# VectorE's side work in an attention pipeline cut into pieces between the row maxima, and the middle bf16 parts moved from ScalarE to GpSimd

## The chip, the core and the metric

The kernel runs on one core of a Trainium2 chip. The metric is the time of one execution on the device in microseconds (us). TensorE is PE in the profile, VectorE is DVE, ScalarE is ACT, GpSimd is POOL, and SP issues most of the DMAs.

## What is computed

Eight sequences of 512 tokens with 128 features go through a tower of convolutions, then attention, then a layer of experts. The change touches attention and the routing that is interleaved with it:

```python
q1, k1, q2, k2, v = heads(x @ Q1_w.T), heads(x @ K1_w.T + K1_b), ...      # 8 heads of 16
a1 = softmax(einsum('bhqd,bhkd->bhqk', q1, k1) / scale)
a2 = softmax(einsum('bhqd,bhkd->bhqk', q2, k2) / scale)
o = einsum('bhqk,bhkd->bhqd', a1 - lam * a2, v)
h = h + group_norm(o) @ out_w.T + out_b
router_logits = layernorm(h) @ router_w.T + bias       # 64 experts
topk_p, topk_i = top_k(softmax(router_logits), 6)      # each token goes to 6 experts, in slots by rank
```

## The kernel before

Three stages follow each other: the tower (to about 420 us), attention with routing (to about 1045 us), and the experts. The attention stage is a pipeline in program order. Sequence `b` is one unit of work, and it is split into 4 groups (2 heads and 2 maps each), a group into 16 units. Every engine runs the same nest: `for t in range(B + 2)`, `for g in range(4)`, `for u in range(16)`; this text writes (g, u) for a place in it. In one step (t, g) five things of different age are under way:

- M: the scores of group (t, g), only for their row maxima. PE writes a 128x512 score tile into one of three banks (`ps_m`), and DVE takes the negated maximum of each row (`nm`). PE may be at most three tiles ahead of DVE.
- X: two groups back, the scores again with the maxima added in as extra rows. PE writes `ps_e` (two banks), ACT takes the exponential (`ex`), and after each four of them PE multiplies by the values (`ps_o`, "pv").
- F: the front of sequence t+1: copy, layer norm (DVE `fstats`, `fmv`; POOL `frstd`, `ztok`), then four projections at (1,1), (1,9), (1,12) and (2,4). Each projection is split into three bf16 parts: high, middle and low.
- T: the tail of sequence t-1: group norm (DVE `gmv`, `gv`, `gvar`; POOL `grs`; DVE `gsc` and `gbi` at (3,9)), output projection, `h2c` at (3,14), its statistics `tstats` and `tmv`, and on POOL `trstd` and the normalised rows `R`.
- R: the routing of sequence t-2: logits, top 8, softmax, mask `M`, ranks on PE, slots, and the index tile `sidx`. POOL then sends the 24 slices of `R` to the experts' buffers with one indirect DMA each ("scatter"): 4 and then 6 of them in g 2, 5 and 4 in g 3, and the last 5 in g 0 of the next t. Only six of the eight sequences are sent in this way.

Every engine works through its list in order, so a wait of one item holds up all that stands behind it. One bank, `psC`, serves the projections, the transposes and the routing in turn, and the next projection waits until ACT has read the one before.

The split of projection j is a chain over two engines. ACT's `split` writes the value in f32 (`q32`) and the high part. POOL's `take_rest` forms `rest = q32 - high`. ACT's `middle` writes bf16 `rest` into `parts`, at (1,5), (1,12), (2,1) and (2,8). POOL's `low` forms `rest - middle`. `q32` is a single buffer, so `split` of j+1 waits for `take_rest` of j.

DVE's `step` puts all other work of DVE into the gaps between two maxima, where a whole piece of it (`output`, `stats`, `split_rows`, a routing stage) stands behind one maximum.

Of the kernel before, what the change touches and what calls it, by code (L numbers as in the profile page):

```python
# [10 lines left out]
ALU = mybir.AluOpType  # L11
# [3 lines left out]
P = 128  # L15
B, S, D = 8, 512, 128
# [457 lines left out]
def attention(nc, io, X, H2, Z2, picks, picked, dram, consts, consts_in, passed, over):  # L474
# [7 lines left out]
    with ExitStack() as ctx:  # L482
# [23 lines left out]
        q32 = sb("q32", [P, S])  # L506
# [369 lines left out]
        def _(act):  # L876
# [21 lines left out]
            def split(b, j):  # L898
# [3 lines left out]
                if not (isinstance(n, int) and n == 0):  # L902
                    act.wait_ge(rest_ready, n)
# [4 lines left out]
                act.activation(q32[:], psC[:], f, **bias)  # L908
# [25 lines left out]
            def step(t, g, par):  # L934
                xn_, xb, xg, xf = at(t, g, 2)
                pn, pb, pg, pf = at(t, g, 3)
                for u in range(UNITS):
# [16 lines left out]
                    if has(t, g, "F"):  # L954
# [25 lines left out]
                    if has(t, g, "R"):  # L980
# [5 lines left out]
                        if (g, u) == (0, 13):  # L986
                            act.wait_ge(shifted_ready, b + 1)
                            act.activation(prob[:], prob[:], ACT.Exp).then_inc(prob_exp, 1)
# [4 lines left out]
        def _(pool):  # L993
# [29 lines left out]
            def take_rest(b, j):  # L1023

                pool.wait_ge(hi_ready, 4 * b + j + 1).then_inc(pool_passed, 1)
                pool.wait_ge(parts_ready, 4 * b + j).then_inc(pool_passed, 1)
                pool.tensor_tensor(rest[:], q32[:], parts[:, j % 2, PLACE[j % 2][0], :], ALU.subtract).then_inc(rest_ready, 1)
# [16 lines left out]
            def keep_picks(b):  # L1044
# [6 lines left out]
                else:  # L1051
                    pool.wait_ge(rows_out, b + 1).then_inc(pool_passed, 1)
# [24 lines left out]
            def step(t, g, par):  # L1077
# [9 lines left out]
                if g == 1:  # L1087
                    if earlier and routed_to_slots(t - 3):
                        pool.wait_ge(scattered, 16 * QT * TOPK * (t - 2)).then_inc(pool_passed, 1)
                        pool.memset(freed[:], 0.0).then_inc(rows_free, 1)  # L1090
                    if F:
                        take_rest(t + 1, 0)
                        low(t + 1, 0)
                        take_rest(t + 1, 1)
                        low(t + 1, 1)
                        take_rest(t + 1, 2)
                cuts = (0, 4, 10, 15, 19)
                sent = routed and routed_to_slots(t - 2)
                if g == 2:
                    if F:  # L1100
                        low(t + 1, 2)
                    if sent:
                        scatter(t - 2, par, *cuts[0:2])
                    if F:
                        take_rest(t + 1, 3)
                        low(t + 1, 3)
# [26 lines left out]
        def _(dve):  # L1133
# [15 lines left out]
            def stats(b):  # L1149
                dve.wait_ge(htok_ready, b + 1)  # L1150
                for q in range(QT):
                    last = dve.bn_stats(fstats[:, q, :], htok[:, q, :])
                last.then_inc(f_stats, 1)
# [720 lines left out]
```

## Time and profile before

| | us |
|---|---|
| median of 3 runs | 1461.46 (1460.9 to 1462.15) |
| the profiled execution's own time | 1464.46 |
| its span, first to last instruction | 1462.4 |
| busy in the span: PE, DVE | 1319.9, 1008.6 |
| busy in the span: ACT, POOL | 694.9, 534.6 |

The own time holds the span and 2.1 us around it. A busy share over the whole span says little here, because the three stages have different limits; the rows further down are taken stretch by stretch inside attention.

### The profile page before, as it was taken

To read this page: it belongs to the slowest core of one execution; us is meant where nothing else is said; L and a number is where in the kernel's file an instruction comes from. 1 tells how busy PE (TensorE), PEld (TensorE's weight loads), DVE (VectorE), ACT (ScalarE), POOL (GpSimd) and SP (SyncE) were. 2 spreads that over 40 slices of the span, in tenths; PEclk is the share of its full clock that TensorE was granted. 3 is DMA by queue.
4 is the path that set the end of the run, shared out by engine and by line. 5 is a ranking of instruction groups with operands and counts; after the bars stand their busy time and mean duration, and the time that the engine had idled before them with its cause. 6 is when DMAs were issued, how large, how long until landed. Compare 5 with 4: busy or idle time off the path is not lost. (4 is left out here: it accounts for less than half of the span.)

```text
span 1462.4 us, 26367 instructions
## 1 busy us (share of the span) xinstructions
PE 1319.9 (90%) x8628; PEld 816.9 (56%) x8628; DVE 1008.6 (69%) x2231; ACT 694.9 (48%) x1330; POOL 534.6 (37%) x607
## 2 busy tenths in 40 slices
PE   5999999999993799889898889897499999999995
PEld 5999999999991233333333333232255665444442
DVE  6566666666661788989788888884267775577775
ACT  3433443344333377767676767666244444222221
POOL 2211121112103312476767576644100000377774
PEclk9999999999995799999999999999599999999998
DMA  7960000000003334150514243200278888567798
GB/s 218 405 248 2 0 0 0 0 0 0 0 1 97 80 86 102 43 154 33 143 50 116 61 97 90 65 10 6 99 273 281 286 284 275 173 189 188 184 180 98
DMA packets 98283, 168.78 MB, mean 115 GB/s; under 512 B 18607, under 2 KB 59958, under 8 KB 94998
## 3 DMA queue, kind: packets, MB, share of 16 engines
q1 hardware_dynamic: 88982, 152.17, 33.4%
q0 software_dynamic: 9216, 15.58, 6.8%
q8 instruction: 41, 0.67, 0.2%
q14 instruction: 44, 0.36, 0.1%
HBM read 95.97 MB, written 74.97 MB: 117 GB/s over the span
## 5 line engine op out<-in xcount | busy, mean ns | idle before, releaser
L1206 DVE TENSOR_REDUCE nm<-ps_m 128x1 f32<-128x512 f32 x512 | 328.3, 681 | 69.5 <-PE ps_m L763 67.3
L946 ACT ACTIVATE ex<-ps_e 128x512 f32<-128x512 f32 x512 | 288.2, 597 | 112.9 <-PE ps_e L778 110.4
L763 PE MATMUL ps_m<-stack 96*128 96x512 bf16 x512 | 200.0, 396 | 41.5 <-DVE nm L1206 29.5
L1788 POOL DMA_INDIRECT got<-expert_out,idx x144 | 141.0, 979 | 260.2 <-DMA expert_out<-yt 216.7
L778 PE MATMUL ps_e<-stack 98*128 98x512 bf16 x512 | 196.2, 385 | 14.5 <-ACT ex L946 11.9
L209 PE MATMUL y<-conv_w,X 128*128 (+1 forms) x1536 | 183.1, 276 | 0.0
L209 PE MATMUL y<-conv_w,hidden 128*128 (+1 forms) x1536 | 182.0, 275 | 0.0
L161 POOL TENSOR_TENSOR X<-X,gb 128x512 f32<-128x512 f32 x64 | 66.4, 1038 | 306.0 <-PE y L209 306.0
L209 PEld LDWEIGHTS y<-conv_w,X 128*128 128x128 f32 x1536 | 178.0, 193 | 0.0
L209 PEld LDWEIGHTS y<-conv_w,hidden 128*128 128x128 f32 x1536 | 176.6, 192 | 0.0
L1073 POOL DMA_INDIRECT dispatched<-R,sidx x144 | 142.2, 987 | 55.6 <-issue 48.1
L763 PEld LDWEIGHTS ps_m<-stack 96*128 96x128 bf16 x512 | 51.8, 102 | 192.0 <-DVE nm L1206 146.0
L368 DVE TENSOR_REDUCE sumsq<-sq 128x4 f32<-128x512 f32 x128 | 87.8, 686 | 98.1 <-ACT sq L268 98.1
L268 ACT ACTIVATE sq<-y 128x512 f32<-128x512 f32 x128 | 76.4, 597 | 143.1 <-PE y L209 143.1
L750 PE MATMUL ps_o<-ex,Vx 128*32 128x512 f32 x1024 | 138.5, 612 | 4.2 <-ACT OT L952 3.4
L1647 ACT ACTIVATE act_g<-pg 128x512 f32<-128x512 f32 x66 | 39.4, 597 | 132.6 <-PE pg L1565 132.6
L778 PEld LDWEIGHTS ps_e<-stack 98*128 98x128 bf16 x512 | 49.8, 98 | 86.2 <-ACT ex L946 68.4
L380 DVE TENSOR_TENSOR z_tower<-y,rstd 128x512 f32<-128x512 f32 x128 | 88.5, 692 | 7.4 <-DVE rstd L374 0.3
L169 PE MATMUL t<-ident_t,z_tower 128*128 128x128 f32 x544 | 81.6, 273 | 4.1 <-DVE z_tower L362 2.3
L273 ACT ACTIVATE std<-sumsq,eps_tower 128x4 f32<-128x4 f32 x128 | 38.0, 297 | 99.0 <-DVE sumsq L368 99.0
L1667 DVE TENSOR_TENSOR hid<-pu,act_g 128x384 f32<-128x384 f32 x64 | 35.6, 556 | 70.0 <-ACT act_g L1621 69.9
L1615 ACT ACTIVATE xT<-px 128x384 f32<-128x384 f32 x128 | 56.1, 488 | 56.0 <-PE px L1525 55.6
(208 smaller groups left out, 1966.3 us busy)
## 6 DMA issues: line engine op xcount, KB each, us to landing
dispatched<-zrow SPq DMA_DIRECT2D x48, 512.0 KB, 5.5
rows<-dispatched SPq DMA_DIRECT2D x32, 768.0 KB, 5.2
expert_out<-yt SPq DMA_DIRECT2D x32, 768.0 KB, 3.7
gates_spread<-dense_gates SPq DMA_DIRECT2D x128, 128.0 KB, 3.7
parts_scratch<-parts SPq DMA_DIRECT2D x32, 384.0 KB, 2.6
stack<-parts_scratch SPq DMA_DIRECT2D x32, 384.0 KB, 7.0
stack<-parts_scratch SPq DMA_DIRECT2D x32, 256.0 KB, 6.0
wgu<-in_experts_gu SPq DMA_DIRECT2D x64, 128.0 KB, 2.1
```

Of the source, the lines that this page charges most:

```text
L169: last = pe_.transpose(dst[:, q * P:(q + 1) * P], src[:, q, :], ident[:])
L209: last = pe_.matmul(ps_y[c % RING][:, q, :], src[:, s, q * P + t:q * P + t + P], W[:, layer, n, t, :], start=(t == 0), stop=(t == TAPS - 1))
L268: act.activation(sq[:, c % 2, :], ps_y[c % RING][:].rearrange("p q d -> p (q d)"), ACT.Square).then_inc(sq_ready, 1)
L368: dve.tensor_reduce(sumsq[:, c % RING, :], sq[:, c % 2, :].rearrange("p (q d) -> p q d", q=QT), AX.X, ALU.add).then_inc(sumsq_ready, 1)
L380: dve.tensor_tensor(z[:, c % RING], ps_y[c % RING][:], rstd[:, c % RING, :].unsqueeze(2).to_broadcast([P, QT, D]), ALU.mult).then_inc(z_re ...
L750: last = pe.matmul(ps_o[32 * j:32 * j + 32, :], Vx[p][:, c, 2 * gg + j % 2, :], ex[:, 4 * (c % 2) + j, :], start=(c == 0), stop=(c == QT - 1))
L763: pe.matmul(ps_m[M_BANK[u]][:], stack[par][2 * mp_][0:KT, h, q * P:(q + 1) * P], stack[par][2 * mp_ + 1][0:KT, h, :], start=True, stop=Tru ...
L778: pe.matmul(ps_e[u % 2][:], stack[p][2 * m_ + 1][0:KM, h, c * P:(c + 1) * P], stack[p][2 * m_][0:KM, h, :], start=True, stop=True).then_in ...
L946: act.activation(ex[:, 4 * (c % 2) + u % 4, :], ps_e[u % 2][:], ACT.Exp, scale=float(HD) ** -0.5).then_inc(exp_done, 1)
L1073: pool.indirect_dma_start(dram["rows_x"], bass.IndirectOffsetOnAxis(ap=sidx[:, q, k:k + 1], axis=0), R[par][:, q, :], None, bounds_check=E ...
L1206: dve.tensor_reduce(nm[:, g % 2, u:u + 1], ps_m[M_BANK[u]][:], AX.X, ALU.max, negate=True).then_inc(max_ready, 1)
L1788: pool.indirect_dma_start(got[m % NG][:, k, :], None, dram["rows_y"], bass.IndirectOffsetOnAxis(ap=idx[:, m, k:k + 1], axis=0)).then_inc(g ...
```

## The change

On ACT, `middle` leaves the loop. POOL's `lower_parts` now forms the middle part with its own subtraction from `q32`, and `q32` has two buffers. On DVE the side work is cut so that each maximum is followed by a small piece. Some of it moves: half of the `tstats` and all of `tmv` into the next t, the mask by four units, and the routing of slots from (1,6) to between (1,5) and (2,0). ACT's exponential of the router moves from (0,13) to (1,1). PE's list is the same.

```diff
-        q32 = sb("q32", [P, S])
+        q32 = sb("q32", [P, 2, S])
@@ ACT, split
-                if not (isinstance(n, int) and n == 0):
-                    act.wait_ge(rest_ready, n)
+                if not (isinstance(n, int) and n < 2):
+                    act.wait_ge(rest_ready, n - 1)
@@ ACT, step
-                        for j, when in enumerate(((1, 5), (1, 12), (2, 1), (2, 8))):
-                            if (g, u) == when:
-                                middle(b, j)
@@ POOL
+            def lower_parts(b, j):
+                n = 4 * b + j
+                pool.wait_ge(hi_ready, n + 1).then_inc(pool_passed, 1)
+                pool.wait_ge(parts_ready, n).then_inc(pool_passed, 1)
+                hi = parts[:, j % 2, PLACE[j % 2][0], :]
+                pool.tensor_tensor(rest[:], q32[:, j % 2], hi, ALU.subtract).then_inc(rest_ready, 1)
+                pool.tensor_tensor(parts[:, j % 2, PLACE[j % 2][1], :], q32[:, j % 2], hi, ALU.subtract
+                                   ).then_inc(mid_ready, 1)
+                low(b, j)
@@ POOL, keep_picks of the last two sequences
-                    pool.wait_ge(rows_out, b + 1).then_inc(pool_passed, 1)
+                    pool.wait_ge(r_chain, r_count(b, 8)).then_inc(pool_passed, 1)
@@ DVE, step
-                    if u == 3 and has(t, g, "Mprev"):
-                        split_rows(mn)
-                    if u == 10 and has(t, g, "Xprev"):
+                    if u in (3, 4) and has(t, g, "Mprev"):
+                        split_rows(mn, u - 3)
+                    if u in (10, 11, 12) and has(t, g, "Xprev"):
...
-                        if (g, u) == (0, 5):
-                            stats(b)
+                        if g == 0 and u in (5, 6, 7):
+                            stats(b, u - 5)
...
+                        if (g, u) == (1, 5):
+                            dve.wait_ge(rank_done, b + 1)
...
-                        if (g, u) == (1, 6):
-                            dve.wait_ge(rank_done, b + 1)
```

DVE's list across the end of g 0 and the start of g 1, in a sequence with slots, before: `nm` is a maximum, `repl` and `M` the mask of the chosen experts, `lsum` and `gsum` the sums of the router's softmax.

```order
L1206 TENSOR_REDUCE nm<-ps_m 128x1
L1287 MATCH_REPLACE repl<-top,logit 128x66 x4
L1206 TENSOR_REDUCE nm<-ps_m 128x1
L1292 TENSOR_TENSOR M<-repl,logit 128x256
L1206 TENSOR_REDUCE nm<-ps_m 128x1 x2
L1296 TENSOR_REDUCE lsum<-prob 128x4
L1297 TENSOR_REDUCE gsum<-prob 128x4
```

The changed kernel from the first piece of `repl` on, where `mp` are the split maxima and `Mv` the mask with ranks:

```order
L1300 MEMSET top 128x4x2
L1303 MATCH_REPLACE repl<-top,logit 128x66 x2
L1212 TENSOR_REDUCE nm<-ps_m 128x1
L1306 MATCH_REPLACE repl<-top,logit 128x66 x2
L1212 TENSOR_REDUCE nm<-ps_m 128x1
L1311 TENSOR_TENSOR M<-repl,logit 128x256
L1212 TENSOR_REDUCE nm<-ps_m 128x1
L1183 CAST mp<-psB 16x128
L1212 TENSOR_REDUCE nm<-ps_m 128x1
L1178 TENSOR_TENSOR mp<-psB,mp 16x128
L1212 TENSOR_REDUCE nm<-ps_m 128x1
L1318 SCALAR_TENSOR_TENSOR Mv<-psC,M 128x256
```

The mask `M` comes later by four maxima, and `Mv` now stands ahead of `lsum`; no gap between two maxima holds more than a short piece.

DVE's list at the end of g 3 and the start of g 0, where `h2c` is the output with the residual and `tstats`, `tmv` are its statistics, before:

```order
L1206 TENSOR_REDUCE nm<-ps_m 128x1 x4
L1248 TENSOR_TENSOR h2c<-psC,H 128x512
L1252 BN_STATS tstats<-h2c 128x6 x4
L1256 BN_AGGR tmv<-tstats 128x2 x4
L1206 TENSOR_REDUCE nm<-ps_m 128x1 x5
```

And in the changed kernel:

```order
L1254 TENSOR_TENSOR h2c<-psC,H 128x512
L1212 TENSOR_REDUCE nm<-ps_m 128x1
L1259 BN_STATS tstats<-h2c 128x6 x2
L1212 TENSOR_REDUCE nm<-ps_m 128x1
L1264 BN_STATS tstats<-h2c 128x6 x2
L1212 TENSOR_REDUCE nm<-ps_m 128x1
L1269 BN_AGGR tmv<-tstats 128x2 x4
```

Between `h2c` and `tmv` there are now three maxima, and POOL's `trstd` waits for `tmv`.

POOL's list from the last five scatters of one sequence to `grs` of the next, before (`rest` is `take_rest`, `parts<-rest,parts` is `low`, `dispatched` is a scatter):

```order
L1073 DMA dispatched<-R,sidx 49152x128 x5
L1090 MEMSET freed 128x1
L1027 TENSOR_TENSOR rest<-q,parts 128x512
L1031 TENSOR_TENSOR parts<-rest,parts 128x512
...
L1073 DMA dispatched<-R,sidx 49152x128 x4
L1027 TENSOR_TENSOR rest<-q,parts 128x512
L1031 TENSOR_TENSOR parts<-rest,parts 128x512
L1073 DMA dispatched<-R,sidx 49152x128 x11
L1006 TENSOR_SCALAR gve<-gvar 128x1
L1008 TENSOR_TENSOR grs<-gve,half 128x1
```

And in the changed kernel, where `parts<-q,parts` is the middle part:

```order
L1074 DMA dispatched<-R,sidx 49152x128 x5
L1030 TENSOR_TENSOR rest<-q,parts 128x512
L1031 TENSOR_TENSOR parts<-q,parts 128x512
L1022 TENSOR_TENSOR parts<-rest,parts 128x512
L1093 MEMSET freed 128x1
...
L1074 DMA dispatched<-R,sidx 49152x128 x4
L1030 TENSOR_TENSOR rest<-q,parts 128x512
L1031 TENSOR_TENSOR parts<-q,parts 128x512
L1022 TENSOR_TENSOR parts<-rest,parts 128x512
L1074 DMA dispatched<-R,sidx 49152x128 x11
L1003 TENSOR_SCALAR gve<-gvar 128x1
L1005 TENSOR_TENSOR grs<-gve,half 128x1
```

Each of the four projections of a sequence has three operations of POOL in place of two, and the first of them stands ahead of `freed`, which waits for the scatters to land.

## Rows read from the trace of the kernel before

**Rows 1.** Stretches: us, busy PE, PEld, DVE, ACT, POOL, PE clock, DMA, GB/s.

```profile
475.00:583.56 108.56, 98.29 (x469) 33.24 (x470) 87.85 (x174) 68.16 (x126) 30.60 (x32) 0.90 0.37 89
583.56:650.28 66.72, 61.13 (x355) 22.85 (x354) 57.33 (x146) 48.86 (x91) 36.23 (x41) 1.00 0.35 89
650.28:716.95 66.67, 59.25 (x344) 22.53 (x342) 57.28 (x146) 48.11 (x89) 46.30 (x54) 1.00 0.36 95
716.95:785.08 68.13, 60.82 (x344) 22.77 (x342) 57.29 (x146) 48.27 (x89) 46.37 (x54) 0.97 0.36 91
785.08:855.99 70.91, 62.44 (x344) 23.45 (x342) 58.80 (x145) 48.15 (x89) 46.37 (x54) 0.95 0.33 82
855.99:924.08 68.09, 60.84 (x344) 23.20 (x342) 57.44 (x145) 48.27 (x89) 46.47 (x54) 0.97 0.34 83
924.08:986.63 62.55, 53.05 (x312) 18.51 (x314) 54.81 (x138) 39.14 (x72) 31.33 (x40) 1.00 0.12 27
650.28:690.24 39.96, 34.11 (x204) 13.42 (x202) 36.92 (x105) 29.34 (x55) 26.17 (x33) 1.00 0.19 54
```

**Rows 2.** Waits from 583 to 925 us: total us, times, longest.

```profile
ACT parts L914 <- POOL rest L1027: 14.1, 9, 2.4
DVE gsc L1237 <- POOL grs L1008: 8.2, 5, 1.6
```

**Rows 3.** POOL's timeline, 657 to 717 us: start, us, instruction, idle before and releaser.

```profile
657.21 0.24 POOL L1006 TENSOR_SCALAR tve<-tmv 128x4 f32<-128x4 f32 x1 [1.86 <-DVE tmv L1256]
663.93 0.23 POOL L1006 TENSOR_SCALAR fve<-fmv 128x4 f32<-128x4 f32 x1 [0.71 <-DVE fmv L1156]
...
681.95 1.16 POOL L1031 TENSOR_TENSOR parts<-rest,parts 128x512 bf16<-128x512 f32 x1 [0.84 <-ACT parts L914]
686.01 1.15 POOL L1027 TENSOR_TENSOR rest<-q,parts 128x512 f32<-128x512 f32 x1 [2.91 <-ACT parts L909]
690.52 1.15 POOL L1027 TENSOR_TENSOR rest<-q,parts 128x512 f32<-128x512 f32 x1 [1.13 <-ACT parts L909]
692.62 1.15 POOL L1031 TENSOR_TENSOR parts<-rest,parts 128x512 bf16<-128x512 f32 x1 [0.95 <-ACT parts L914]
...
698.75 1.19 POOL L1027 TENSOR_TENSOR rest<-q,parts 128x512 f32<-128x512 f32 x1
700.78 1.16 POOL L1031 TENSOR_TENSOR parts<-rest,parts 128x512 bf16<-128x512 f32 x1 [0.84 <-ACT parts L914]
...
716.34 0.58 POOL L1008 TENSOR_TENSOR grs<-gve,half 128x1 f32<-128x1 f32 x1 [0.18 <-POOL gve L1006]
```

**Rows 4.** Timeline of DVE and PE, 717 to 726 us.

```profile
716.95 0.16 DVE L1237 TENSOR_TENSOR gsc<-grs,gnw 128x1 f32<-128x1 f32 x1 [1.63 <-POOL grs L1008]
718.16 0.39 PE L763 MATMUL ps_m<-stack 96*128 96x512 bf16 x1 [0.94 <-DVE nm L1206]
720.50 1.06 PE L750 MATMUL ps_o<-ex,Vx 128*32 128x512 f32 x8
724.31 0.39 PE L763 MATMUL ps_m<-stack 96*128 96x512 bf16 x1 [1.76 <-DVE nm L1206]
725.48 1.94 PE L750 MATMUL ps_o<-ex,Vx 128*32 128x512 f32 x8
```

**Rows 5.** DVE's timeline, 681 to 686 us, the end of the slot work.

```profile
681.18 0.43 DVE L1324 TENSOR_TENSOR slot<-slot,Mv 128x256 f32<-128x256 f32 x1
...
682.39 0.75 DVE L1330 TENSOR_SCALAR none<-v 128x32 f32<-128x32 f32 x1
683.18 0.19 DVE L1333 SCALAR_TENSOR_TENSOR sidx<-v,none 128x32 int32<-128x32 f32 x1
683.29 2.48 DVE L1206 TENSOR_REDUCE nm<-ps_m 128x1 f32<-128x512 f32 x4
```

**Rows 6.** DVE's timeline at the end of attention: the last sequence.

```profile
1043.26 0.41 DVE L1296 TENSOR_REDUCE lsum<-prob 128x4 f32<-128x256 f32 x1
...
1044.66 0.42 DVE L1316 SCALAR_TENSOR_TENSOR Mv<-psC,M 128x256 f32<-128x256 f32 x1
```

More of the change, by code:

```diff
@@ L1147, in _, with stats @@
             dve.memset(freed[:], 0.0).then_inc(rows_free, 2)
[L1149 to L1153, printed above, removed]
+            def stats(b, part):
+                if part == 0:
+                    dve.wait_ge(htok_ready, b + 1)
+                if part < 2:
+                    for q in (2 * part, 2 * part + 1):
+                        last = dve.bn_stats(fstats[:, q, :], htok[:, q, :])
+                    if part == 1:
+                        last.then_inc(f_stats, 1)
+                    return
                 dve.wait_ge(f_stats, b + 1).then_inc(dve_passed, 1)
@@ L1163, in take_rest, with split_rows @@
                     dve.wait_ge(parts_ready, n)
-                dve.tensor_tensor(rest[:], q32[:], parts[:, j % 2, PLACE[j % 2][0], :], ALU.subtract).then_inc(rest_ready, 1)
+                dve.tensor_tensor(rest[:], q32[:, j % 2], parts[:, j % 2, PLACE[j % 2][0], :], ALU.subtract).then_inc(rest_ready, 1)
             def first():
-                stats(0)
+                for part in range(3):
+                    stats(0, part)
                 for j in range(4):
                     take_rest(0, j)
-            def split_rows(n):
+            def split_rows(n, part):
+                src = psB[0:UNITS, 0:P]
+                if part == 1:
+                    dve.wait_ge(mp_chain, n + 1)
+                    dve.tensor_tensor(mp[:, 1, :], src, mp[:, 0, :], ALU.subtract).then_inc(rows_ready, 1)
+                    return
                 dve.wait_ge(nm_turned, n + 1)
@@ L1249, in step @@
                                               ).then_inc(h2_ready, 1)
+                        if (g, u) == (3, 15):
                             dve.wait_ge(h2_ready, b + 1)
-                            for q in range(QT):
+                            for q in (0, 1):
+                                dve.bn_stats(tstats[:, q, :], h2c[:, q, :])
+                    b = t - 2
+                    if has(t, g, "R"):
+                        if (g, u) == (0, 0):
+                            for q in (2, 3):
                                 last = dve.bn_stats(tstats[:, q, :], h2c[:, q, :])
                             last.then_inc(t_chain, 1)
+                        if (g, u) == (0, 1):
                             dve.wait_ge(t_chain, 3 * b + 3).then_inc(dve_passed, 1)
@@ L1261, in step @@
                                 for q in range(QT):
-                                    last = dve.tensor_scalar(R[1 - par][:, q, :], h2c[:, q, :], tmv[:, q, 0:1],
+                                    last = dve.tensor_scalar(R[par][:, q, :], h2c[:, q, :], tmv[:, q, 0:1],
                                                              trstd[:, q:q + 1], ALU.subtract, ALU.mult)
                                 last.then_inc(z2_ready, 1)
-                    b = t - 2
-                    if has(t, g, "R"):
-                        if (g, u) == (0, 11):
+                        if (g, u) == (0, 12):
                             dve.wait_ge(logit_done, b + 1)
```

118 lines of the change are left out of this document (62 added, 56 removed).

## The prediction

> **What bounds the kernel now.** The change lies in attention alone, so I read busy time by stretch first [rows 1]. I cut attention at each `gsc`, the instruction of DVE at (3,9) that waits for POOL, since it comes once per sequence. The stretches from 583.56 to 924.08 are five full rounds, with every stage in them; they last 66.7, 66.7, 68.1, 70.9 and 68.1 us, 340.5 together. PE is busy for 59 to 62 us of each, DVE for 57 to 59, ACT for 48, and POOL for 46 in four of them. No engine is full; they take turns in waiting. The reader is to see that 6 to 9 us per round are lost between engines, and that POOL, which looks idle for 20 us, must be counted in the waits.
>
> The waits say where [rows 2]. ACT waits 14.1 us for POOL's `rest` before `middle`, and DVE waits 8.2 us at `gsc` in five places for `grs`. The timeline of DVE and PE shows a round's end [rows 4]: DVE waits 1.63 at `gsc`, after which PE has a hole of 0.94; then DVE's block `h2c`, `tstats`, `tmv` keeps PE from its third bank, and the hole is 1.76. Behind it eight pv matmuls take 1.94 us in place of 1.06: the clock has fallen to its lower level of 1.2 GHz. The mean clock of that round is 0.97, of the two before it 1.00 [rows 1].
>
> POOL's timeline shows why `gsc` waits [rows 3]. From the high part of the third projection (690.24, 0.28 before POOL's next row) POOL does not rest except for ACT: `rest` and `low` of it, 4 scatters, `rest` and `low` of the fourth, 11 scatters, `grs`. That chain is 26.7 us long, and DVE is ready for `gsc` 1.63 before its end. So a round has two parts: 40.0 us from `gsc` to the third high part, where DVE and PE set the pace, and the other 26.7 of 66.7, where POOL does [rows 1].
>
> **First part: the pieces.** In its 40.0 us DVE is busy 36.9 and PE 34.1 [rows 1]. What the pieces give is the difference: with blocks of DVE of at most about 0.8 us beside a maximum, the three banks cover them, and PE need not stand still for 0.94, 1.76 and the like. DVE must do less work before the third projection, too. `slot` times `Mv` to `sidx` ran from 681.18 to 683.37, 2.2 us ahead of it [rows 5], and now lies at (1,13) to (2,0), behind the maximum at (1,9) that releases this projection's place in PE's list. So DVE has 36.9 - 2.2 = 34.7 us, PE 34.1, and the last step over ACT adds about 1 to PE's. The floor is 35 and the ceiling is today's 40.0. I take 36.5, as two engines so evenly loaded do not fit together without loss.
>
> **Second part: the middle on POOL.** `middle` costs ACT about 0.6 each and its waits, and that goes. POOL gets a third operation of the same shape as `low`, 1.15 us [rows 3]. In return it no longer waits for ACT between `rest` and `low`, 0.95 and 0.84 in these rows, but keeps a wait for its own result like the 0.18 before `grs`. Net per projection: 1.15 + 0.18 - 0.95 = 0.4 for the third and 0.5 for the fourth. From the third high part to `gsc` this is 26.7 + 0.9 = 27.6 us. All of it is on the path, since DVE is already waiting there. Nothing on ACT or DVE shortens it.
>
> **POOL's whole round.** With this, does POOL itself become the bound? From its `grs` at 650.3 the rows give: `tve` at 657.2 after a wait of 1.86 for `tmv`. `tmv` now has three more maxima ahead of it (four take 2.48 [rows 5], so 0.6 each) and no own wait, so 1.8 later. The wait of 0.71 for `fmv` goes in return, as POOL is late by then. The scatters that end at 678.3 in this trace (28.0 after `grs`) end at 29.1. Four projections at 3 x 1.15 + 0.18 + 0.15, 3.8 each, would make it 36.9 before the third, if the high parts are there: the second one's 2.91 and the third one's 1.13 of waiting [rows 3] are what POOL has to spare. From there 3.8 for the third, 5.0 for 4 scatters (693.77 to 698.75), 3.6 for the fourth and 15.0 for 11 scatters and `grs` (701.94 to 716.92): 64.3 us. By the third high part it is 36.5 + 27.6 = 64.1. Both agree, and I take 64.3 as a floor that the round meets.
>
> **The clock.** In such a round DVE reaches `gsc` after some 36.5 + 24.8 us and waits 3 us, not 1.63, so PE's hole there grows from 0.94 to about 2.4. The hole of 1.76 was followed by the lower clock [rows 4], and the two rounds before, whose lists are the same but for five scatters, kept 1.00 [rows 1]; so it is not sure to fall. When it falls right behind `gsc`, the eight pv matmuls lose 0.9 and the tiles around them as much again; `h2c` and `tmv` come some 1 us later, and POOL waits for `tmv`. I add 1.1 to the round: 65.4. Both ends: 0 where the clock holds, and 1.4, the difference between the rounds of 66.7 and 68.1, where it falls each time.
>
> **Sum.** Second to fifth full round: 66.67 + 68.13 + 70.91 + 68.09 = 273.8 against 4 x 65.4 = 261.6, a gain of 12.2. First full round, in which POOL has 36 us of work and is not full: 66.7 to about 64.7, 2.0. The round from 924.08, without front work: DVE has 54.8 of 62.55 and its blocks go, 2.0 (0 to 4). The start, 475 to 583.56: there PE is busy 98 of 108 at a clock of 0.90, and neither routing nor scatters exist; 1.0 (0 to 3) [rows 1]. The end costs: for the last sequence `lsum` to `gate` ran beside the ranks on PE and ahead of `Mv`; now they come behind it, from 1043.26 to 1044.66 in this trace [rows 6], so 1.3 us more before the experts start. Its cover is PE's ranks, and it is gone for the last sequence only. q32's second buffer, the later mask and the earlier `Mv` cost nothing: DVE has three banks of lead for them. Together 12.2 + 2.0 + 2.0 + 1.0 - 1.3 = 15.9. The profiled execution took 1464.46, so it would take 1448.6; the median is 3.0 below it, so I predict 1461.5 - 15.9, rounded 1445.5.
>
> **A rule against it.** DVE's `none` on a 128x32 tile takes 0.75 us, and `sidx` on the same tile 0.19; POOL's `low` ran from 681.95 to 683.11, and `none` ended right with it [rows 3, 5]. More subtractions on POOL are more such meetings. The Trainium skill, SBUF — State Buffer, "Who interferes with whom", states that VectorE and GpSimd share one pair of ports as an exclusive lock, and that whoever comes second blocks for the whole instruction. By that rule four more subtractions can only cost; the trace agrees at this place, and the maxima, which read PSUM, keep their 0.6. As a mechanism here: four more subtractions of 1.15 us per round, each of which may catch one DVE piece for about half its length, 4 x 0.6 = 2.3 us per round. In a round set by POOL this costs nothing; where DVE sets it, it is a rival.
>
> **The rivals.**
> - *The pieces help little.* The first part shortens only to 38.5, since the side work is now spread but as long, and PE's own bursts of projection and pv starve DVE. Round: 38.5 + 27.6 = 66.1; with the clock's 0.6, 66.7. Gain 7 for the four, 1 for the first, 2 elsewhere, less 1.3: 1453. For it: DVE at 36.9 of 40.0. Against: PE's holes are named after DVE.
> - *The clock holds.* All rounds sit on 64.3, the first at 63.7: 16.6 + 3.0 + 3.0 + 2.0 - 1.3 = 23: 1438. For it: the 1.76 hole goes, and the round with 1.00 had such holes. Against: the longer hole at `gsc`.
> - *The port.* 2.3 more in a DVE-bound first part, less the POOL slack: rounds at 66.5, 1452.
> - *Slower.* POOL's chain grows by 0.9 per round while the first part stays at 40.0, because the mask and ranks come later and hold PE at (1,4) and (1,9): 67.6 per round and the clock's 1.4 in each, 69.0 on average against 68.1. Five times 0.9, plus 1.3: 1467. It decides where the first part gives back less than 0.9.
>
> **How the numbers follow.** Chances: my forecast 0.55 (its own range 1441 to 1450), little help 0.17, clock holds 0.13, port 0.05, slower 0.07, and 0.03 for a balance near zero. The range 1437 to 1455 takes in the first four and leaves some 0.15 out. A measurement tells about 0.2%, 2.9 us, from no change. Faster: 0.89; same 0.04; slower 0.07.
>
> **What the profile will show.** Right: ACT's waits for `rest` gone; PE's hole behind `tmv` under 0.6; the first part at 35 to 38; from the third high part to `gsc` 27.6; DVE's wait at `gsc` near 3 us and more than the 8.2 in total; rounds of 64 to 66 that are alike; 1.3 more at the end. Wrong: a `gsc` wait that stays at 1.6 or vanishes, new holes at the ranks or at `features`, or rounds of over 67. The prediction fails if the first part does not shorten, or if POOL's added operations are much over 1.15.

## The result and the profile after

The changed kernel took 1451.86 us (median of 6 runs, 1445.72 to 1453.56) beside 1461.18 us for the kernel before (6 runs, 1459.69 to 1463.9): ratio 0.993, 95% interval 0.991 to 0.995. It is faster, by 9.3 us where 15.9 were forecast; 1451.86 lies in the range of 1437 to 1455. A second set of runs on another chip (below) gave 0.9904, 0.989 to 0.9918. The profiled execution took 1451.31 us, with a span of 1449.2.

First the stretches of after, cut at each `gsc` as in [rows 1]: us, busy PE, PEld, DVE, ACT, POOL, PE clock, DMA, GB/s. The last row is the part of one round from `gsc` to the third high part.

```profile
477.94:585.60 107.66, 98.93 (x468) 33.29 (x470) 86.51 (x174) 63.83 (x118) 39.50 (x40) 0.89 0.37 88
585.60:650.09 64.49, 61.14 (x355) 22.94 (x354) 56.18 (x146) 46.60 (x87) 40.78 (x45) 1.00 0.40 96
650.09:716.81 66.72, 61.57 (x338) 22.84 (x338) 56.88 (x146) 46.10 (x85) 50.67 (x58) 0.95 0.35 94
716.81:781.52 64.71, 60.62 (x350) 22.85 (x346) 58.37 (x145) 46.08 (x85) 50.72 (x58) 1.00 0.39 96
781.52:846.60 65.08, 59.94 (x339) 22.39 (x338) 57.63 (x146) 46.10 (x85) 50.68 (x58) 0.97 0.34 88
846.60:911.21 64.61, 60.57 (x350) 22.85 (x346) 58.32 (x146) 46.05 (x85) 50.55 (x58) 1.00 0.38 89
911.21:971.46 60.25, 52.90 (x311) 18.39 (x314) 53.19 (x138) 39.05 (x72) 31.32 (x40) 1.00 0.12 28
716.81:753.17 36.36, 34.34 (x206) 13.53 (x202) 34.92 (x96) 27.96 (x52) 28.29 (x35) 1.00 0.26 62
```

The five full rounds, 585.60 to 911.21, take 64.5 to 66.7 where [rows 1] has 66.7 to 70.9. POOL is busy for 50.7 us in four of them where it had 46, and ACT is down by 2. The five rounds together fell from 340.5 to 325.6.

The waits of after from 586 to 912 us (total us, times, longest), which answer to [rows 2]. ACT has no line for POOL's `rest` any more; POOL now waits for `tmv`; `gsc` still waits in five places.

```profile
POOL tve L1003 <- DVE tmv L1269: 22.8, 5, 8.9
POOL rest L1030 <- ACT parts L909: 12.5, 9, 4.0
DVE gsc L1243 <- POOL grs L1005: 7.7, 5, 2.3
```

POOL's timeline of after, around the third projection of a round and at the `gsc` that follows, as in [rows 3] (start, us, instruction, idle before and releaser):

```profile
753.45 1.23 POOL L1030 TENSOR_TENSOR rest<-q,parts 128x512 f32<-128x512 f32 x1 [0.86 <-ACT parts L909]
754.65 1.14 POOL L1031 TENSOR_TENSOR parts<-q,parts 128x512 bf16<-128x512 f32 x1
755.97 1.16 POOL L1022 TENSOR_TENSOR parts<-rest,parts 128x512 bf16<-128x512 f32 x1 [0.18 <-POOL parts L1031]
758.05 0.99 POOL L1074 DMA_INDIRECT dispatched<-R,sidx  x1 [0.92 <-DVE sidx L1356]
...
780.91 0.58 POOL L1005 TENSOR_TENSOR grs<-gve,half 128x1 f32<-128x1 f32 x1 [0.18 <-POOL gve L1003]
```

The middle part costs 1.14, as forecast, and the wait between `rest` and `low` is the 0.18. What was not forecast is the 0.92 ahead of the first scatter: POOL now waits for `sidx`. DVE's timeline at that place shows why `sidx` is late; compare `none` and `sidx` in [rows 5].

```profile
755.89 0.17 DVE L1353 TENSOR_SCALAR none<-v 128x32 f32<-128x32 f32 x1
756.09 1.09 DVE L1356 SCALAR_TENSOR_TENSOR sidx<-v,none 128x32 int32<-128x32 f32 x1
```

`sidx` took 1.09 us, not 0.19, and it ended at 757.18, right behind POOL's `low` (757.13). This is so in the last three of the five rounds. A few microseconds earlier in a round `otok` is held in the same way (once in each of the last four rounds, 1.12 to 1.13), and there PE is held too. DVE, then PE, then POOL of after, one round earlier, 686 to 694 us:

```profile
686.50 1.13 DVE L1200 TENSOR_TENSOR otok<-on 128x128 f32<-128x128 f32 x1
```

```profile
688.28 0.39 PE L763 MATMUL ps_m<-stack 96*128 96x512 bf16 x1 [0.88 <-DVE nm L1212]
690.07 0.54 PE L763 MATMUL ps_m<-stack 96*128 96x512 bf16 x1 [0.74 <-DVE nm L1212]
690.40 0.63 PE L778 MATMUL ps_e<-stack 98*128 98x512 bf16 x1
691.82 1.92 PE L750 MATMUL ps_o<-ex,Vx 128*32 128x512 f32 x8
```

```profile
686.31 1.16 POOL L1022 TENSOR_TENSOR parts<-rest,parts 128x512 bf16<-128x512 f32 x1 [0.18 <-POOL parts L1031]
```

The first hole of PE, 0.88, stands behind `otok`, which ended at 687.63, right behind POOL's `low` (687.47): this is what the prediction calls the port. The second, 0.74, has another cause, as it stays when `otok` is no longer held (below). Behind the two the clock falls to its lower level (eight pv matmuls 1.92 in place of 1.06). The pair stands in each of the last four rounds, with 0.86 to 0.89 first, and the clock fell behind it in two of them, not in the two others. Behind `gsc`, where [rows 4] led me to expect it, the hole follows the wait. Waits of 2.34, 1.88 and 1.83 had holes of 1.65, 1.19 and 1.14 behind them, and the clock fell once, behind the 1.65. Two waits of 0.82 had no hole over 0.31. Behind `tmv` no such hole is left. One of the short waits:

```profile
716.81 0.16 DVE L1243 TENSOR_TENSOR gsc<-grs,gnw 128x1 f32<-128x1 f32 x1 [0.82 <-POOL grs L1005]
```

The end of attention, which answers to [rows 6]: `lsum` now behind `Mv`, which waits 1.02 for PE's ranks.

```profile
1028.70 0.42 DVE L1318 SCALAR_TENSOR_TENSOR Mv<-psC,M 128x256 f32<-128x256 f32 x1 [1.02 <-PE psC L870]
1029.04 0.41 DVE L1327 TENSOR_REDUCE lsum<-prob 128x4 f32<-128x256 f32 x1
...
1029.98 0.42 DVE L1337 TENSOR_TENSOR gate<-prob,grec 128x256 f32<-128x256 f32 x1
```

### The profile page after: what moved, and what is told of

It is laid out like the page before. It is cut to its first block and busy times, and to the rows that moved or that the text cites. A ratio compares the mean times of both kernels' runs of the same rounds, so it can differ in the third digit from the quotient of the medians.

```text
span 1449.2 us, 26358 instructions
## 1 busy us (share of the span) xinstructions
PE 1322.7 (91%) x8628; PEld 818.8 (56%) x8628; DVE 1004.5 (69%) x2231; ACT 679.7 (47%) x1302; POOL 566.2 (39%) x635
## 5 line engine op out<-in xcount | busy, mean ns | idle before, releaser
L1212 DVE TENSOR_REDUCE nm<-ps_m 128x1 f32<-128x512 f32 x512 | 339.4, 680 | 63.1 <-PE ps_m L763 59.9
L1690 DVE TENSOR_TENSOR hid<-pu,act_g 128x384 f32<-128x384 f32 x64 | 35.5, 555 | 71.0 <-ACT act_g L1644 70.9
```

Source lines behind the costliest of these rows:

```text
L1212: dve.tensor_reduce(nm[:, g % 2, u:u + 1], ps_m[M_BANK[u]][:], AX.X, ALU.max, negate=True).then_inc(max_ready, 1)
```

## The experiments

After the result my theory was that the two halves of the change add up: the pieces shorten the first part of a round, and the middle on POOL costs 0.9 in the second. The first four runs test it. Each ratio is taken against the kernel before on the same chip.

### Each half alone

The pieces alone: DVE's list of after, and on ACT and POOL the lists of before.

```diff
-        q32 = sb("q32", [P, 2, S])
+        q32 = sb("q32", [P, S])
@@ ACT, step
+                        for j, when in enumerate(((1, 5), (1, 12), (2, 1), (2, 8))):
+                            if (g, u) == when:
+                                middle(b, j)
@@ POOL, step
-                        lower_parts(t + 1, 0)
+                        take_rest(t + 1, 0)
+                        low(t + 1, 0)
```

> The changed kernel's order on VectorE, but ScalarE forms the middle parts as before the change, with one q32. In the changed kernel a full round from one gsc to the next took 64.5, 66.7, 64.7, 65.1 and 64.6 us: about 36.4 to the third high part and 28.3 from there. Theory 1 (the pieces carry the gain, the moved subtraction costs GpSimd's chain about 0.9 to 1.6 us per round and gives back ScalarE's waits): first part 37 to 38, second part 26.7 to 27.0, rounds of 64 to 65, so the whole kernel is as fast as the changed one or up to 5 us faster, 1447 to 1453 us. Theory 2 (both edits are needed, ScalarE's wait for rest decides): rounds of 66 or more and 1457 us or more.

Measured: 1467.49 us, ratio 1.0017 (1.0 to 1.0033). The theory fell: with the pieces alone nothing is gained. The rounds are 64.3, 70.3, 69.3, 70.7 and 69.2. In the first of them no five scatters stand ahead of `rest` yet, and it is as short as in after. In the others ACT stands still. POOL's, ACT's and PE's timelines of this run:

```profile
673.71 0.97 POOL L1073 DMA_INDIRECT dispatched<-R,sidx  x1 [0.30 <-issue]
676.14 0.10 POOL L1090 MEMSET freed<- 128x1 f32 x1 [1.46 <-DMA dispatched<-R,sidx]
676.39 1.15 POOL L1027 TENSOR_TENSOR rest<-q,parts 128x512 f32<-128x512 f32 x1 [0.15 <-issue]
```

```profile
677.57 0.63 ACT L914 ACTIVATE parts<-rest 128x512 bf16<-128x512 f32 x1 [4.12 <-POOL rest L1027]
```

```profile
678.74 0.61 PE L778 MATMUL ps_e<-stack 98*128 98x512 bf16 x1 [3.81 <-ACT ex L946]
680.85 1.92 PE L718 MATMUL psC<-zT,wproj 128*128 128x512 f32 x2
```

POOL's `rest` of the first projection stands behind the last five scatters and `freed`. It starts 30.1 us after `gsc`, and 29.7 in the same round of the kernel before: it hardly moves, as it hangs on `tmv`, `R` and the scatters. The pieces bring ACT to `middle` 2.4 us earlier, 27.1 instead of 29.5. So all that DVE gained turned into ACT's wait: 4.12 here, 1.37 at this place before, in sum 24.7 us in place of the 14.1 of [rows 2]. ACT's exponentials stand behind it, PE's hole is 3.81, and the clock falls.

The middle alone: ACT and POOL of after, DVE's list of before (the cut is against after).

```diff
-                    if u in (10, 11, 12) and has(t, g, "Xprev"):
+                    if u == 10 and has(t, g, "Xprev"):
...
-                        if g == 0 and u in (5, 6, 7):
-                            stats(b, u - 5)
+                        if (g, u) == (0, 5):
+                            stats(b)
```

> The order on VectorE as before the change, but GpSimd forms the middle parts and q32 has two buffers. Theory 1: GpSimd's chain from the third high part to gsc grows from 26.7 to 27.6 or more, the first part loses only ScalarE's stall of about 1 us: rounds within 1 us of those before (66.7, 66.7, 68.1, 70.9, 68.1), no gain clear of noise, 1459 to 1465 us. Theory 2 (ScalarE's waits of 14.1 us in all were the cost): rounds 2 us shorter and 1452 us or less.

Measured: 1470.71 us, ratio 1.0032 (1.0017 to 1.0047), rounds of 67.6, 70.5, 68.6, 68.6 and 69.1. From the third high part to `gsc` it is 27.5 to 27.8, around the forecast 27.6. ACT's wait is gone, and its place is taken by DVE's long blocks: the waits of PE in this run, from 583 to 926 us, where the kernel before has 21.2 us and after 11.3.

```profile
PE ps_m L763 <- DVE nm L1204: 32.8, 34, 1.8
```

So the pieces alone gain nothing, the middle alone costs 0.3%, and both together gain 0.7 to 1%. The pieces need ACT free of POOL, and ACT's freedom is worth nothing while DVE holds PE. One thing stays mixed in: the list of POOL that came with the middle also puts `rest` ahead of `freed` (745.16 and 748.74 in after), while in the pieces alone `freed` waits 1.46 for the scatters to land and `rest` comes behind it. The pieces with this order and the middle still on ACT were not run, so how much of the 4.12 the order alone would take away is not shown.

### What pins POOL

Two runs leave out the last five scatters of each sequence, so they leave out part of the work, and their times are single ones. The first has them out of after, the second out of the pieces alone; the count of landed scatters that `freed` waits for is lowered to match.

```diff
-                    if earlier and routed_to_slots(t - 3):
-                        scatter(t - 3, 1 - par, 19, 24)
```

> The changed kernel without the last five scatters of each sequence (19 in place of 24, so some tokens miss an expert), which takes 6.4 us per round out of GpSimd's list in g 0. If GpSimd is full for the whole round, rounds fall by more than 1 us, to 63.5 or less. If GpSimd sets only the part from the third high part to gsc, and VectorE and TensorE the part before it, rounds stay at 64 to 65, and GpSimd's subtractions in g 1 come earlier, so other short operations of VectorE are the ones that stretch from 0.2 to 1 us.

> The pieces alone (ScalarE keeps the middle parts) without the last five scatters of each sequence. With them, ScalarE waited 4.1 us at the first middle for GpSimd's rest, which stands behind the five scatters, TensorE stood still for 3.8, and rounds took 69 to 71 us. If that wait is what turned the pieces alone into no gain, then without the five scatters GpSimd's rest comes in time, the wait falls under 1 us, and all rounds take 64 to 65.5 us. If the double use of q32 or ScalarE's load is the cause, rounds stay over 67.

Measured: 1438.85 and 1432.69 us. The first has rounds of 64.4, 64.0, 65.6, 64.0 and 65.6: POOL no longer has a full round, but 4 + 11 scatters still stand ahead of `grs`, `gsc` waits 2.2 and PE's hole behind it is 1.5. The second is the one to look at, two of its stretches (columns as in the first fence):

```profile
710.01:773.69 63.68, 59.47 (x344) 22.44 (x342) 55.38 (x145) 47.77 (x89) 41.49 (x49) 1.00 0.36 91
773.69:837.39 63.70, 59.49 (x344) 22.43 (x342) 55.38 (x145) 47.78 (x89) 41.51 (x49) 1.00 0.36 89
```

With the five scatters away, the same lists that took 69 to 71 us take 63.7, at a clock of 1.00 throughout, and with the middle still on ACT. ACT's wait at the first `middle` is gone; 1.6 to 1.8 is left at the fourth. It was not `middle` on ACT that cost, but `rest` behind the scatters. Of the two runs the one with the middle on ACT is the shorter, by 6 us. So, as far as single executions on two chips tell, moving the middle to POOL is in itself a cost, which pays only because those scatters are there.

### The order of POOL's list

After with `grs` three scatters earlier: 12 of the slices ahead of it in place of 15.

```diff
-                cuts = (0, 4, 10, 15, 19)
+                cuts = (0, 4, 10, 12, 19)
```

> The changed kernel with one edit: GpSimd computes grs after 12 of a sequence's scatters and not after 15, so three scatters of 1.27 us move from before grs to behind it. Theory 1 (the third high part to gsc is GpSimd's chain): the wait at gsc of 0.8 to 2.3 us goes, the second part falls from 28.3 to about 26.5, where TensorE and VectorE limit it, tmv is waited for less, and rounds fall to 62 to 63.5: 3 to 10 us faster than the changed kernel. Theory 3 (VectorE and TensorE limit the second part by now): the wait goes but turns into waits elsewhere, rounds stay within 0.5 us of 64.7.

Measured: 1448.19 us, ratio 0.9868 (0.9844 to 0.9891), beside 0.9904 and 0.993 of the change. No `gsc` waits any more, and the rounds are 62.1, 63.0, 64.9, 64.6 and 64.9. It costs nothing behind `gsc`, since POOL had stood still there for `tmv` for 3.1 us (22.8 in five places, fence of the waits): `tve` comes 8.5 us after `gsc`, without a wait, where it came at 8.1 with one. What is left in the longer rounds is the pair of holes, 0.97 behind `otok` and then 0.74, at 808.73 and 810.51 in one of them, with the low clock right behind. The round of 63.0 has the same pair and kept 1.00.

The same edit in the kernel before:

> The kernel before with one edit: POOL forms grs three scatters earlier. It asks whether this order alone is worth what it was worth in the changed kernel. Theory: the wait at gsc (1.6 us) goes, but three scatters then lie between grs and tve, so that tve, R, the last five scatters and rest of the next projection come later against gsc, and ACT's wait at middle(0) grows from 1.4 to over 3 us: rounds of 66 to 68 and a total within 3 us of before. Rival: POOL's wait at gsc is all that bounds it: rounds of 65 and 8 us faster, ratio 0.9945.

Measured: 1457.96 us (12 runs), ratio 0.9962 (0.9948 to 0.9977), between what the theory and its rival gave. The wait at `gsc` is gone, the rounds are 65.0, 66.9, 66.6, 66.7 and 65.6, and ACT's wait for `rest` did not grow: 9.6 us against the 14.1 of [rows 2]. The theory had `rest` coming later. Counted from `gsc`, it came after 30.3 to 30.5 us in the last four rounds. Before, it had come after 29.7 in the one of them at full clock, but after 31.1 to 32.3 in the three where the clock fell. ACT was ready for `middle` after 30.3 to 31.8 us, where it had been 29.5 once and 31.1 three times. So POOL's delay of 0.6 is less than what the three rounds with the fall of the clock had lost before. The sixth round rose from 62.55 to 67.1, which a later run explains.

### The port

After with `otok` written as a reduction over one input that holds both maps, in place of an addition of two.

```diff
-                    dve.tensor_tensor(otok[:, :, 2 * gg:2 * gg + 2, :], on[:, :, 0:2, :], on[:, :, 2:4, :], ALU.add
+                    dve.tensor_reduce(otok[:, :, 2 * gg:2 * gg + 2, :].rearrange("p q h c -> p q (h c)"),
+                                      on[:].rearrange("p q (m h) c -> p q (h c) m", m=2), AX.X, ALU.add
```

> The changed kernel with one operation of VectorE written in another way: otok, the sum of two halves of on, is a reduction with one input from SBUF in place of an addition with two. Port theory (a VectorE operation with two inputs in SBUF waits while GpSimd subtracts): otok took 0.29 us alone and up to 1.13 when it met a subtraction; as a reduction it takes about 0.4 wherever it stands, never more than 0.5, while gsum, gate and sidx keep their stretches to about 0.9 to 1.1, and TensorE's hole of about 0.9 near (1,14) shrinks; rounds fall by 0 to 1 us. Rival (the stretches are something else, as a wait for a semaphore that the profile counts in the operation): the reduction also shows up to 1.1 us at the same place, rounds unchanged.

Measured: 1445.15 us (4 runs, 1443.04 to 1448.48), ratio 0.9866 (0.9849 to 0.9882). Groups of DVE's instructions from 583 to 912 us (busy us, mean ns). After:

```profile
L1200 DVE TENSOR_TENSOR otok<-on 128x128 f32<-128x128 f32 x20 | 9.4, 472 | 0.0
L1337 DVE TENSOR_TENSOR gate<-prob,grec 128x256 f32<-128x256 f32 x5 | 4.0, 790 | 0.0
L1356 DVE SCALAR_TENSOR_TENSOR sidx<-v,none 128x32 int32<-128x32 f32 x5 | 3.6, 729 | 0.2
L1331 DVE SCALAR_TENSOR_TENSOR gsum<-lsum,gsum 128x4 f32<-128x4 f32 x5 | 3.4, 688 | 0.0
```

With the reduction:

```profile
L1200 DVE TENSOR_REDUCE otok<-on 128x128 f32<-128x256 f32 x21 | 8.7, 414 | 0.0
L1337 DVE TENSOR_TENSOR gate<-prob,grec 128x256 f32<-128x256 f32 x5 | 4.0, 790 | 0.0
L1354 DVE TENSOR_SCALAR none<-v 128x32 f32<-128x32 f32 x5 | 3.1, 618 | 0.0
L1357 DVE SCALAR_TENSOR_TENSOR sidx<-v,none 128x32 int32<-128x32 f32 x5 | 1.0, 192 | 0.2
```

And the pieces alone without five scatters, where no subtraction of POOL falls on these three (there it falls on a product in `slot` instead, 1.13 in place of 0.41):

```profile
L1200 DVE TENSOR_TENSOR otok<-on 128x128 f32<-128x128 f32 x21 | 5.9, 282 | 0.0
L1337 DVE TENSOR_TENSOR gate<-prob,grec 128x256 f32<-128x256 f32 x5 | 2.1, 417 | 0.0
L1331 DVE SCALAR_TENSOR_TENSOR gsum<-lsum,gsum 128x4 f32<-128x4 f32 x5 | 0.7, 139 | 0.0
```

The addition takes 0.28 undisturbed and up to 1.13; the reduction took 0.41 to 0.42 in every instance. `gate`, which still has two inputs, stayed at 790 ns. `sidx` fell back to 0.19, but only because the meeting moved to `none` ahead of it: 618 ns where it had 270 in after. `none` is a `TENSOR_SCALAR` with one input, so one input alone did not keep an operation from being held; the reduction was never held. The Trainium skill, SBUF — State Buffer, "Who interferes with whom", says that a DVE instruction with two inputs in SBUF contends with a GpSimd instruction that reads SBUF, and that a `tensor_reduce` on this chip never does; the rows of `otok` and `gate` agree. PE shows the same. In each of the last four rounds its hole behind `otok` is gone or 0.20, and the 0.74 stays, so the 0.74 isn't the port's:

```profile
684.53 0.39 PE L763 MATMUL ps_m<-stack 96*128 96x512 bf16 x1
686.32 0.39 PE L763 MATMUL ps_m<-stack 96*128 96x512 bf16 x1 [0.74 <-DVE nm L1213]
```

The clock did not fall there in any of the four. In its one profile this kernel's rounds (64.5, 65.7, 65.5, 63.9, 65.5) are no shorter than those of after, as a hole behind `gsc` and the low clock come back in three of them. That the reduction by itself makes the kernel faster is therefore only seen in the times.

The other half of the meeting is POOL. After with the middle part as a copy of `rest`:

```diff
-                pool.tensor_tensor(parts[:, j % 2, PLACE[j % 2][1], :], q32[:, j % 2], hi, ALU.subtract
-                                   ).then_inc(mid_ready, 1)
+                pool.wait_ge(rest_ready, n + 1).then_inc(pool_passed, 1)
+                pool.tensor_copy(parts[:, j % 2, PLACE[j % 2][1], :], rest[:]).then_inc(mid_ready, 1)
```

> The changed kernel, but GpSimd forms the middle part by copying rest to bf16 (one input) and not by its own subtraction from q32. GpSimd's copy of 128x256 took 0.39 us, so one of 128x512 should take about 0.75 in place of 1.15, with one more wait for its own result of 0.15 to 0.2: the chain from the third high part to gsc is 0.4 to 0.5 shorter. If that chain sets the round, rounds fall by 0.2 to 0.5 us and the kernel is 1 to 3 us faster than the changed one; if not, nothing.

Measured: 1444.7 us, ratio 0.9867 (0.9851 to 0.9884), five rounds of 63.8 to 64.0 at a clock of 1.00. The second part of a round is 27.7 in place of 28.3 to 28.7. `sidx` is still held there (0.94 on average), so POOL's shorter list is one part of the gain. The other is that `otok` took 0.79 at most and PE's hole behind it went from 0.88 to 0.52, and the clock held. The run does not tell the two apart. The copy takes about half of the subtraction (POOL's group in this run: busy us, mean ns, idle before):

```profile
L1032 POOL CAST parts<-rest 128x512 bf16<-128x512 f32 x28 | 17.1, 609 | 4.7 <-POOL rest L1030 4.7
```

### What adds up

The early `grs` and the reduction together, then with the copy and with `lsum` to `gate` ahead of `Mv` for the last sequence:

> The changed kernel with grs after 12 scatters and otok as a reduction. Grs early alone gave rounds of 62.1, 63.0, 64.9, 64.6 and 64.9 us. The later ones held TensorE's holes of 0.97 and 0.74 us at (1,14) and (2,0), behind otok and sidx stretched to over 1 us, and a fall of the clock right after. Port theory: otok's stretch goes, the first hole shrinks to under 0.4, the clock holds more often, rounds of 62 to 63.5 throughout, 2 to 6 us faster than with grs early alone. Rival: the holes come from PE's own order and stay, same time.

> The changed kernel with grs ahead of the last seven scatters, otok as a one-input reduction, the middle part as a copy of rest (so POOL reads one input and no longer q32), and, for the last sequence alone, lsum to gate ahead of Mv. Theory: each takes away a cost that another run has shown, and they add up only in part, as the rounds of the version with the first two are already down to 62.2 us, where PE and DVE set the pace: rounds of 61 to 62.2, and the experts' first matmul 1.0 to 1.3 us earlier behind the last gsc. Total 2 to 5 us below the version with the first two, ratio 0.978 to 0.980. Rival: POOL does not matter any more, the rounds stay at 62.2 and only the 1.3 us of the end are gained, 0.9806.

```diff
+                        early = 5 if isinstance(b, int) and b == B - 1 else 0
-                        if (g, u) == (1, 7):
+                        if (g, u) == (1, 7 - early):
```

Measured: 1437.22 us, ratio 0.9815 (0.9802 to 0.9829), and 1435.06 us on the next chip, ratio 0.9814 (0.9801 to 0.9826). The ratios do not tell the two apart. The first has rounds of 62.1, 62.2, 62.2, 62.2 and 62.7, with a hole of 0.18 to 0.29 behind `otok` and then the 0.74 in each of the last four, at a clock of 1.00. The second has 61.7 once and then 62.1 to 62.2: POOL matters hardly any more, as the rival said. From the last `gsc` to the experts' first matmul it takes 22.0 us, as before the change (23.0 in after), so the end's 1 us is back. But the sixth round is 67.3 us in it, and this is a loss of its own. Two stretches of it, and PE's timeline:

```profile
831.60:893.75 62.15, 59.31 (x347) 22.51 (x350) 56.74 (x146) 46.01 (x86) 48.68 (x59) 1.00 0.38 91
893.75:961.00 67.25, 59.09 (x323) 20.51 (x326) 53.77 (x138) 39.88 (x74) 31.19 (x40) 0.92 0.14 30
```

```profile
911.89 1.11 PE L699 MATMUL psC<-ident,R 128*128 128x128 f32 x4 [4.30 <-POOL R L1121]
```

PE waits for `R`, and POOL was late with it:

```profile
898.75 0.97 POOL L1075 DMA_INDIRECT dispatched<-R,sidx  x1 [0.31 <-issue]
904.71 0.98 POOL L1075 DMA_INDIRECT dispatched<-R,sidx  x1 [4.99 <-issue]
```

Scatters follow each other at 0.30 us. This one waited 4.99, with nothing that the trace names as its releaser. It is the 114th of the kernel's scatters. In every profile of this study the same number waited, for 3.0 to 6.5 us, also in the two runs without five scatters, where the 114th is the last slice of the sixth sequence and not the 18th of the fifth. It stands between `grs` and `R` in after as well, where PE's wait for `R` was 1.91; with `grs` early three more scatters stand there, and the wait is 4.30. The edit sends it behind `R`:

```diff
-                cuts = (0, 4, 10, 12, 19)
+                cuts = (0, 4, 10, 12, 17 if t == 6 else 19)
@@ g 0 of the next t
-                        scatter(t - 3, 1 - par, 19, 24)
+                        scatter(t - 3, 1 - par, 17 if t == 7 else 19, 24)
```

> The version with all three edits, and one more at a single place. In all thirteen profiles POOL stands still for 3.0 to 6.5 us ahead of its 114th scatter, the 18th slice of the fifth sequence, with no releaser that the trace shows. With grs early this slice stands ahead of tve and R, and PE waits 4.30 us for R at 911.89, after which the clock is low (0.74 from 911 to 931); that round lasts 67.25 us where its neighbours have 62.15. The edit lets this one sequence send slices 18 and 19 behind R, with its last five. Theory: the pause moves with its slice to a place where POOL has slack, tve comes 4 us or more earlier, PE's wait for R goes under 1.4, and the round falls to about 62.5: 4 to 5 us below the version with all three, ratio 0.978 to 0.979. Rival: the pause belongs to the time or to POOL's list and not to the slice, and comes ahead of R all the same, or the clock falls at another hole: round 66 to 67, ratio 0.981.

Measured: 1430.35 us beside 1463.4, ratio 0.9785 (0.9759 to 0.9812), the shortest full kernel of the study. Its interval meets that of the version before it (from 0.9801), so the ratios alone hardly separate them; the round does. The last two stretches, and the 114th scatter:

```profile
830.12:892.27 62.15, 59.31 (x347) 22.52 (x350) 56.71 (x147) 46.03 (x86) 48.59 (x59) 1.00 0.37 91
892.27:950.92 58.65, 54.43 (x323) 18.86 (x326) 53.65 (x138) 39.65 (x74) 31.28 (x40) 1.00 0.16 35
```

```profile
911.27 1.11 POOL L1075 DMA_INDIRECT dispatched<-R,sidx  x1 [3.20 <-issue]
```

The pause went with its slice and is now covered; the round fell by 8.6 us, more than the 4 to 5 expected, since the low clock behind it went too. The profile keeps 1.00 through all six rounds.

### The change once more

> The changed kernel once more, on another chip and beside the kernels below. In its first profile its tower starts at 38.6 us (first matmul of the convolutions), where seven of the eight profiles of its relatives and of the kernel before have 35.9 to 36.8 and one has 37.4, and the kernel before had been profiled 3.3 us above its own median. Theory: both are chance of those executions; attention alone is 18.6 us shorter, of which 15.7 is left at the last gsc counted from the start. So the convolutions should start near 36 and the ratio should be 0.988 to 0.990. Rival: the late start belongs to this program, and it starts again near 38.6 with a ratio of 0.993.

Measured: 1449.58 us beside 1463.24, ratio 0.9904 (0.989 to 0.9918). The tower's first convolution starts at 36.8 us and not at 38.6, and the rounds are 64.5, 65.8, 65.1, 65.1 and 65.1, as in the first profile. So the late start belonged to that execution. The version with all three edits showed it too (38.3 us), in a profile that lay 3.5 us above its median.

## Why the prediction was right, and where it was not

The direction was right, and the time fell in the range. By its steps:

**First part, the pieces.** Forecast 36.5 us; measured 36.4 in three rounds, 36.7 in one, and 38.0 in the one with the low clock behind `gsc`. Right in size. What I did not see is that this gain depends on the other half of the change, so that the forecast was right here in part by luck: the sum has POOL's waits for ACT, 0.95 and 0.84, but no term for ACT's waits for POOL's `rest` (14.1 in [rows 2]), while the pieces alone turn one of them into 4.12 and lose everything.

**Second part, the middle on POOL.** Forecast 27.6; measured 27.8, 28.7, 28.4, 28.7 and 28.3. The operation costs what was said, and without the pieces the part is 27.5 to 27.8. The step that failed is that the part was added up from POOL's own rows, with no wait for ACT or DVE in it. In three rounds POOL's first scatter waits 0.92 for `sidx`, as in the row shown, and `sidx` is late by the port. In the round of 28.7 at the low clock it is `low` and the fourth high part that come late (waits of 0.48 and 0.91). The term was 0.2 to 1.1 us too small per round.

**POOL's whole round.** The floor of 64.3 held: 64.5 to 66.7. The 66.7 is the round in which the clock fell behind `gsc` and `tve` waited 4.7 for `tmv`.

**The clock.** The forecast said that `gsc` would wait about 3 us, over 8.2 in total, and that the clock would fall behind it. The waits were 2.3, 0.8, 1.9, 0.8 and 1.8, 7.7 in total, because the longer second part was partly DVE's and PE's own. (By the rows DVE's share of the second part is 26.7 - 1.63 = 25.1, not 24.8, and the wait so 2.5.) The clock fell there once; in two other rounds it fell behind the pair of holes that `otok` begins. The price of 1.1 per round was about right for a wrong place. It is by luck that the sum of the second to the fifth round, 261.1 us against 261.6, agrees better than its terms do.

**The rule against.** The port was named and given a chance of 0.05 as what sets the rounds. It is real: `otok`, `gate`, `sidx` and `gsum` are longer by 2.2 us per round than undisturbed, taken from the groups shown. Not all of this came with the change. In the kernel before `otok`, `none` and a product in `slot` (on average 493, 628 and 652 ns, at the least 292, 180 and 425) were held for 1.5 us per round already. The port bounds no round by itself, yet the first of the two holes that the clock falls behind is its work, and it delays the scatters. As a rival (rounds of 66.5) it did not come true. The 0.05 was the chance of that rival; in the forecast itself the port stands with no cost.

**The sum.** In the profiled pair attention up to the last `gsc` shortened by 18.6 us: start 0.9 (forecast 1.0), first round 2.2 (2.0), the next four 12.7 (12.2), the sixth 2.3 (2.0), and 0.5 behind it that I had not counted. The end cost 1.0 (1.3, where [rows 6] give 1.4), as 1.02 of the moved work could have run in `Mv`'s wait. That is 17.6 where 15.9 were forecast. But the medians are 9.3 apart. What took it lies outside attention: in that execution attention began 2.9 us later, and the experts took 1.5 more, for no reason in the diff; and the profiled execution of before was itself 3.3 above its median of 1461.18. The repeat began 0.5 earlier than the kernel before instead, and its median lies 13.7 us below that of the kernel before. So the failed assumption is that two executions of these kernels are equal outside the change to within a microsecond: the six runs of after spread over 8 us. What makes single executions begin late, or differ by so much, stays open.

**The rivals.** "Slower" lost because the first part gave back 3.6, not under 0.9; "little help" and "clock holds" name rounds of 66.1 to 66.7 and of 64.3, and the five seen are one of 66.7 and four of 64.5 to 65.1; but the second shows what was to be had: with the clock at 1.00 in all five full rounds (the copy) they are 64.0.

## What to carry to other kernels

Ask of each engine's list which item is pinned to something that the change doesn't move, and who waits for it: speeding up an engine in front of a pinned item only lengthens the wait, and two edits that each lose can gain together. Where one engine waits at a place and stands ready a few microseconds later elsewhere (POOL: nothing to do for 3.1 us behind `grs`), the order of its list is the cheapest edit; here one number in a tuple was worth about as much as half of the change. Look for short operations of VectorE that fall beside work of GpSimd and end right with it. A reduction over one input took the place of a two-input addition here and was never held; it costs 0.41 in place of 0.28 where nothing meets it. One input alone is no guarantee, as `none` shows.

## What the runs showed of the hardware

- A subtraction of GpSimd (128x512, 1.15 us) holds up short operations of VectorE until it ends. Of those with two inputs in SBUF, in after, `sidx` went from 0.19 to 1.09, `otok` 0.28 to 1.13, `gsum` 0.14 to 0.84, `gate` 0.42 to 0.88. Of those with one, `none` went from 0.17 to 0.70, and the reduction that forms `otok` stayed at 0.41 to 0.42. GpSimd's own times stay at 1.14 to 1.27, and the maxima, which read PSUM, at 0.6 to 0.7.
- GpSimd copies 128x512 from f32 to bf16 in 0.61 us, where a subtraction takes 1.16.
- The 114th scatter of the kernel (an indirect DMA of GpSimd) is preceded by a pause of 3.0 to 6.5 us in all 14 profiles, wherever it stands in time (905 to 969 us). Its cause isn't in the trace.
- The low clock follows on quite different things: on holes of 0.88 or 0.89 and then 0.74 close together in two rounds of after, and not on 0.89 and 0.74 or 0.86 and 0.74 in two others; on one of 4.30 in the version with all three edits; on 1.06 and then 1.76 in one round of the middle alone, and not on 1.07 and 1.76 in its rounds of 68.6. With the first of the pair down to 0.52 (the copy) or to 0.29 and less (the reduction, alone and with the early `grs`) it never fell at that place. The length of a hole alone did not tell it here.
